# Layer 1's aggregation: fewer held windows, three dense tiles gathered earlier, windows picked in bf16 parts

## The diff under test

Blocked windows become 12, filled from the last 36 chunks; dense tiles become 27 a bucket, in three parts of nine. The first three dense tiles of every bucket hold its lowest `dst` rows, below node 2048; their row numbers are worked out in the short stage between the edge passes, the rows are stored a second time in `h1_low` by the first four quads of the dense layers, and GpSimd gathers them (`gather_early`) from quad 8 of that stage on, so that 24 gathers a bucket are left in Layer 1. 26 tiles are held, from row 9172 on, each as three bf16 parts that add up to the float32 value: one bf16 product with 384 columns picks all three, and VectorE adds the parts out of PSUM (`add_parts`), window by window, with two PSUM banks in turn, in place of ScalarE's copy. Spreads are two bf16 products a window. The weight matrices, `match` and the windows' reductions are put in a new order on VectorE, picks and dense products in a new order on TensorE. Several buffers are laid over ones that are free by then. Cut to its core:

```diff
-LEAD = 6
+LEAD = 8
...
-BLOCKED = 16
+BLOCKED = 12
 PER_WINDOW = 3
-DENSE_TILES = 24
+DENSE_TILES = 27
 BLOCKS = 3
-HELD_TILES = 34
+HELD_TILES = 26
+EARLY_TILES = 3
+LOW_QUADS = 4
...
+    h1_low = nc.dram_tensor("h1_low", [LOW_ROWS, F], FP32).ap()
...
+        if v == 1:
+            dve.wait_ge(pre_record_in, 16)
+            chain.link(nc.vector.tensor_scalar(
+                pre_code[:, :, :],
+                pre_record[:, :, :].rearrange("p b (j w) -> p b j w", w=2)[:, :, :, 0],
+                -1.0, 0.0, ALU.add, ALU.max))
+            chain.link(nc.vector.tensor_scalar(
+                pre_dst[:, :, :], pre_code[:, :, :], BUCKET.bit_length() - 1, None,
+                ALU.logical_shift_right))
+            nc.vector.tensor_scalar(pre_at[:, :, :], pre_dst[:, :, :], float(LOW_ROWS - 1),
+                                    0.0, ALU.min, ALU.max)
+            chain.link(nc.vector.tensor_scalar(pre_past[:, :, :], pre_dst[:, :, :],
+                                               -float(LOW_ROWS - 1), None, ALU.add))
+            chain.link(nc.vector.tensor_reduce(pre_over[:, :], pre_past[:, :, :],
+                                               axis=AX.XY, op=ALU.max))
+            nc.vector.tensor_tensor(crowd[:, :], crowd[:, :], pre_over[:, :], ALU.max)\
+                .then_inc(crowd_ready, 1)
...
+    def store_low(q):
+        if isinstance(q.c, int) and 0 <= q.c < LOW_QUADS:
+            sp.dma_start(quad_rows(h1_low, q, 0, 4, P), h1[q.h][:, :, :])\
+                .then_inc(low_stored[q.h], 16)
...
+        store_low(q.back(3))
...
-    quads(pool, add_bias)
+    def gather_early(b):
+        for j in range(EARLY_TILES):
+            pool.indirect_dma_start(
+                pre_rows[j][:, b, 0:F], None, h1_low,
+                bass.IndirectOffsetOnAxis(ap=pre_at[:, b, j:j + 1], axis=0),
+            ).then_inc(pre_in, 16)
+
+    each_quad = -(-NB // (NQ - LEAD))
+    for c in range(NQ):
+        add_bias(Quad(c, c % 2))
+        if c == LEAD:
+            for h in range(2):
+                pool.wait_ge(low_stored[h], 16 * (LOW_QUADS // 2))
+        if c >= LEAD:
+            for b in range(each_quad * (c - LEAD), min(each_quad * (c - LEAD + 1), NB)):
+                gather_early(b)
...
+        if isinstance(q.c, int) and 2 <= q.c < LOW_QUADS + 2:
+            dve.wait_ge(low_stored[q.h], 16 * (q.c // 2))
...
-held = tensor(ctx, "g_held", [P, HELD_TILES, F])
...
+held = tensor(ctx, "g_held", [P, HELD_TILES, 3, F], BF16)
+pick = [tensor(ctx, f"g_pick{e}", [P, PW, BLOCKS, P], BF16) for e in range(2)]
...
-pw = [bank(ctx, f"g_pw{e}", [P, PW, F]) for e in range(2)]
+pw = [bank(ctx, f"g_pw{j}", [P, 3, F]) for j in range(2)]
...
-            record[r][:, :, :].rearrange("p j w -> p (j w)"),
-            sorted_table[bass.ds(q.c * REGION + BLOCKED * P + r * (PT * P), PT * P), :]
+            record[r][:, 0:LIVE, :].rearrange("p j w -> p (j w)"),
+            sorted_table[bass.ds(q.c * REGION + (EARLY_TILES + r * LIVE) * P, LIVE * P), :]
             .rearrange("(p j) w -> p (j w)", p=P)).then_inc(record_in[r], 16)
+        sp.dma_start(
+            record[r][:, LIVE, :],
+            sorted_table[bass.ds(q.c * REGION, EARLY_TILES * P), :]
+            .rearrange("(p j) w -> p j w", p=P)[:, r, :]).then_inc(record_in[r], 16)
...
+        after(sp, held_ready, j)
...
-            for j in range(PT):
+            for j in range(LIVE):
...
-        nc.scalar.copy(win_row[e][:, :, 0:F], pw[e][:, :, :]).then_inc(rows_taken, 1)
...
+    for j in range(2):
+        act.wait_ge(held_in, 16 * (j + 1))
+        nc.scalar.copy(held[:, j * HP:(j + 1) * HP, 0, :], load_h).then_inc(high_ready, 1)
+        act.wait_ge(rest_ready, j + 1)
+        nc.scalar.copy(held[:, j * HP:(j + 1) * HP, 1, :], rest_h).then_inc(middle_ready, 1)
...
+            at = slice(r * PW + j, r * PW + j + 1)
+            nc.tensor.matmul(sp_[e][:, j, :], in_tile[q.h][:, at].to_broadcast([P, P]),
+                             ident_b[:, :], start=True, stop=False)
+            last = nc.tensor.matmul(sp_[e][:, j, :], of_tile[q.h][:, at].to_broadcast([P, P]),
+                                    ident_b[:, :], start=False, stop=True)
+        last.then_inc(spread, 1)
...
+    def pick_rows(q, r, j):
+
+        n, e = step(q, r), even(q, r)
+        tile = pe.value_load(win_tile[0:1, r * PW + j:r * PW + j + 1], min_val=0,
+                             max_val=HELD_TILES - BLOCKS)
+        if j == 0:
+            pe.wait_ge(pick_ready, n + 1)
+        after(pe, reduced, PW * n + j - 1)
...
-                sp_[e][:, j, :],
-                from_first[q.h][:, r * PW + j:r * PW + j + 1].to_broadcast([P, P]),
-                ident[:, :], start=True, stop=True)
...
-                    pw[e][:, j, :], pick[e][:, j, i, :],
-                    held[:, bass.ds(tile + i, 1), :].rearrange("p t f -> p (t f)"),
-                    start=(i == 0), stop=(i == BLOCKS - 1))
+                pw[j % 2][:, :, :].rearrange("p s f -> p (s f)"), pick[e][:, j, i, :],
+                held[:, bass.ds(tile + i, 1), :, :].rearrange("p t s f -> p (t s f)"),
+                start=(i == 0), stop=(i == BLOCKS - 1))
         last.then_inc(picked, 1)
...
+    def rows_of(q, r, j):
+        if j < LIVE:
+            return h_row[r][:, j, :]
+        return pre_rows[r][:, bass.ds(q.c, 1), :].rearrange("p k f -> p (k f)")
...
-        pe.wait_ge(rows_taken, n + 1)
         for j in range(PW):
+            pe.wait_ge(reduced, PW * n + j + 1)
...
-            pick_rows(q, r)
+            pick_rows(q, r, 0)
+            pick_rows(q, r, 1)
             sum_dense(q, r, 0)
+            pick_rows(q, r, 2)
+            sum_dense(q, r, 1)
+            pick_rows(q, r, 3)
+            sum_dense(q, r, 2)
             spread_nodes(*later(q, r))
-            sum_dense(q, r, 1)
-            sum_dense(q, r, 2)
             sum_windows(q, r)
...
+        chain.link(nc.vector.tensor_scalar(win_dst[:, :], win_dst[:, :], -float(FIRST_HELD),
+                                           0.0, ALU.add, ALU.max))
+        nc.vector.tensor_scalar(win_bits[1][:, :], win_dst[:, :], P - 1, None,
+                                ALU.bitwise_and)
+        chain.link(nc.vector.tensor_scalar(win_bits[2][:, :], win_dst[:, :], 2 ** 15 - P,
+                                           None, ALU.bitwise_and))
+        nc.vector.tensor_scalar(neg_lo[q.h][:, :], win_bits[0][:, :], -1.0, None, ALU.mult)
+        nc.vector.tensor_copy(in_tile[q.h][:, :], win_bits[1][:, :])
+        nc.vector.tensor_tensor(of_tile[q.h][:, :], win_bits[2][:, :], win_base[:, :],
                                 ALU.subtract).then_inc(win_unpacked, 1)
...
+    def add_parts(q, r, j):
+
+        n, e = step(q, r), even(q, r)
+        if j == 0:
+            after(dve, win_summed, n - 1)
+        dve.wait_ge(picked, PW * n + j + 1)
+        nc.vector.tensor_reduce(win_row[e][:, j, 0:F],
+                                pw[j % 2][:, :, :].rearrange("p s f -> p f s"),
+                                axis=AX.X, op=ALU.add).then_inc(reduced, 1)
...
+            if not outside(q):
+                add_parts(q, r, 0)
+                add_parts(q, r, 1)
             spread_weights(*later(q, r), 0)
+            if not outside(q):
+                add_parts(q, r, 2)
+            spread_weights(*later(q, r), 1)
+            if not outside(q):
+                add_parts(q, r, 3)
+            spread_weights(*later(q, r), 2)
             match(*later(q, r))
-            spread_weights(*later(q, r), 1)
-            spread_weights(*later(q, r), 2)
             unpack(q.back(-1), r)
...
+    for j in range(2):
+        dve.wait_ge(high_ready, j + 1)
+        nc.vector.tensor_tensor(rest_h, load_h, held[:, j * HP:(j + 1) * HP, 0, :],
+                                ALU.subtract).then_inc(rest_ready, 1)
+        dve.wait_ge(middle_ready, j + 1)
+        nc.vector.tensor_tensor(held[:, j * HP:(j + 1) * HP, 2, :], rest_h,
+                                held[:, j * HP:(j + 1) * HP, 1, :], ALU.subtract)\
+            .then_inc(held_ready, 1)
```

More of the change, by code:

```diff
@@ L193, in resnorm_gnn @@
         ew = tensor(top, "ew", [P, NU * TPU])
[L194 to L199, removed]
+        edge_room = tensor(top, "edge_room", [P, 3 * NU * TPU])
+        dist, dirs, slot = (edge_room[:, j * NU * TPU:(j + 1) * NU * TPU] for j in range(3))
+        aberr_room = tensor(top, "aberr_room", [P, max(VIEWS * NU * TPU, NB * (F + 1))])
+        aberr = aberr_room[:, 0:VIEWS * NU * TPU].rearrange("p (v m) -> p v m", v=VIEWS)
         slot_b = tensor(top, "slot_b", [P, NU * TPU], BF16)
@@ L1731, in _ @@
                         pool.wait_ge(a_stored[s], 16 * (NT // 2))
+        pre_rows = [tensor(top, f"pre_rows{j}", [P, NB, F + 1])[:, :, :] for j in range(EARLY_TILES - 1)]
+        pre_rows.append(aberr_room[:, 0:NB * (F + 1)].rearrange("p (b f) -> p b f", b=NB))
         with ExitStack() as both:
@@ L1861, in resnorm_gnn @@
                 h1_stored = [sem(ctx, f"h1_stored{h}") for h in range(2)]
```

(32 more changed lines are left out.)

146 lines of the change are left out of this document (82 added, 64 removed).

## The computation

```python
x = layernorm(x + L0(x, edges))           # four views, weights from distances, batch norm, MLP
h = relu(x @ W.T + b)                     # Layer 1, D = 128
deg = segment_sum(edge_weight, row)       # row = src, col = dst
deg = where(deg < 0.5, deg + 1, deg)
out = segment_sum((edge_weight / deg[row])[:, None] * h[col], row)
x = layernorm(x + out)
```

## Baseline

| | |
|---|---|
| median of three runs | 4717.03 us (4712.99 to 4722.71) |
| the profiled execution | 4726.99 us, span 4725.3 us |
| busy share of the span | PE 80%, PEld 71%, DVE 73%, ACT 55%, POOL 62% |
| granted TensorE clock, mean | 0.907 |
| DMA | 506.04 MB, mean 107 GB/s |
| chain that ended last | PE 34%: picks 12%, dense products 11%, window products 7%, spreads 4% |

### Profiler output for the unedited kernel

How to read it: one execution, slowest core, us unless ns; L and a number is a source line. 1 busy time by engine, 2 the same in 40 slices (tenths; PEclk the granted TensorE clock), 3 DMA queues, 4 the chain that set the end, 5 groups by cost and what they waited for, 6 DMA issues and landing times. The chain is left out here.

```text
span 4725.3 us, 114575 instructions
## 1 busy us (share of the span) xinstructions
PE 3796.6 (80%) x29047; PEld 3358.5 (71%) x29047; DVE 3453.0 (73%) x9711; ACT 2594.2 (55%) x6421; POOL 2924.6 (62%) x3003
## 2 busy tenths in 40 slices
PE   6577777777677771898888188799999999999999
PEld 4355555555555550888887077699999999999998
DVE  3888888888888888888888666556666666666665
ACT  3455555555555552676776034356666666666665
POOL 3677777777777771666665000077666666666664
PEclk9788888888888885999999599999999999999999
DMA  5344444444444441787887733332222222222222
GB/s 141 103 108 109 110 109 107 112 107 108 111 110 109 108 111 32 188 208 197 206 202 190 248 121 124 106 79 60 55 58 55 57 55 57 56 56 56 56 56 43
DMA packets 520212, 506.04 MB, mean 107 GB/s; under 512 B 294357, under 2 KB 419873, under 8 KB 520135
## 3 DMA queue, kind: packets, MB, share of 16 engines
q1 hardware_dynamic: 387286, 275.14, 20.7%
q0 software_dynamic: 95728, 195.53, 18.2%
q10 hardware_dynamic: 37121, 34.46, 2.3%
HBM read 335.96 MB, written 168.89 MB: 107 GB/s over the span
## 5 line engine op out<-in xcount | busy, mean ns | idle before, releaser
L2301 POOL DMA_INDIRECT g_h_row<-h_table,g_at_dst x1176 | 1116.1, 949 | 508.4 <-issue 314.4
L831 POOL DMA_INDIRECT w_src_row<-node_table,w_at_src x1099 | 1104.7, 1005 | 340.3 <-issue 287.1
L1513 PE MATMUL w_pw<-w_weighed,w_row_in 128*128 128x224 f32 x3140 | 627.0, 357 | 177.6 <-ACT w_weighed L1480 113.7
L1513 PEld LDWEIGHTS w_pw<-w_weighed,w_row_in 128*128 128x128 f32 x3140 | 584.7, 191 | 219.8 <-issue 176.9
L2510 DVE TENSOR_TENSOR g_pick<-g_sp,g_node_f 128x1536 f32<-128x1536 f32 x196 | 344.4, 1757 | 540.8 <-PE g_sp L2382 538.8
L1526 POOL DMA_INDIRECT w_row_in<-node_table,w_at_late x471 | 475.1, 1009 | 300.0 <-issue 134.4
L2398 PE MATMUL g_pw<-g_held,g_pick 128*128 x4704 | 611.2, 280 | 12.9 <-DMA g_held<-h_table 7.6
L2398 PEld LDWEIGHTS g_pw<-g_held,g_pick 128*128 128x128 f32 x4704 | 558.9, 192 | 49.1 <-issue 45.1
L2412 PE MATMUL g_ps<-g_h_row,g_same 128*128 128x129 f32 x4704 | 589.7, 275 | 0.0
L942 PE MATMUL w_pr<-ident_b,w_slots 128*56 128x128 bf16 x1570 | 169.0, 248 | 501.9 <-ACT w_apart L884 462.9
L2412 PEld LDWEIGHTS g_ps<-g_h_row,g_same 128*128 128x128 f32 x4704 | 556.4, 192 | 0.0
(11 more groups left out here) (306 smaller groups left out, 6524.5 us busy)
## 6 DMA issues: line engine op xcount, KB each, us to landing
gathered<-w_src_row SPq DMA_DIRECT2D x157, 462.0 KB
w_row_in<-gathered SPq DMA_DIRECT2D x157, 462.0 KB
aggT<-w_total SPq DMA_DIRECT2D x157, 224.0 KB
aggT<-w_zeros ACTq DMA_DIRECT2D x157, 159.5 KB
a_in<-aggT SPq DMA_DIRECT2D x50, 500.0 KB
a_again<-aggT SPq DMA_DIRECT2D x24, 1024.0 KB, 6.6
g_h_row<-h_table,g_at_dst POOLq DMA_INDIRECT x1176
w_src_row<-node_table,w_at_src POOLq DMA_INDIRECT x1099
```

The source lines that it names most:

```text
L831: pool.indirect_dma_start(src_row[q.h][:, k, :], None, node_table, bass.IndirectOffsetOnAxis(ap=at_src[q.h][:, k:k + 1], axis=0),).then_in ...
L1513: last = nc.tensor.matmul(pw[b % 4][:, :, :], row_in[s][:, b % 2 * TPU + k, 0:F], weighed[b % 4][:, k, :, :], start=(k == 0), stop=(k == T ...
L2301: pool.indirect_dma_start(h_row[r][:, j, 0:F], None, h1_table, bass.IndirectOffsetOnAxis(ap=at_dst[r][:, j:j + 1], axis=0),).then_inc(rows ...
```

## Timing with the edit

Change in run time: -2.8%.

The changed kernel takes 4585.4 us (median of 4 runs, 4581.8 to 4588.75) where the kernel before takes 4715.01 on the same chip: ratio 0.9724 (95% interval 0.9712 to 0.9736), 130 us less. The profiled execution took 4588.75, span 4587.1. Forecast were 4624, and 93 us less than the profiled execution before; the sign and the mechanism held, the gain is 45 us larger between the profiled executions (138.2). By medians it is 37 larger: the profiled execution before lies 12 above the median of its kernel, the one after 3.

What follows compares the result with a forecast made beforehand. TensorE bound the kernel in Layer 1, GpSimd 3.4 us a bucket under it. 49 x (31.0 - 33.36) = -115.6, + 17.4 + 3 + 2, gave -93: 4727 to 4634, forecast 4624 as median; range 4555 to 4705.

Steps and rivals of the forecast that it cites:

- the mechanism: Layer 1: the round trip between TensorE and VectorE sets the bucket, 31.0 us instead of 33.36, GpSimd's 29.95 just under it.
- 17.4 + 5: Up to the first pick: 17.4 us later by loads, copies and subtracts, plus 3 in dense layers and 2 before them.
- 115.6: Layer 1 buckets: 49 x (31.0 - 33.36), the time saved in the stage, in us.
- The plain steps: Layer 1: the two steps of a bucket in which no pick waits for a reduction, 9.12 us each.
- rival 3: Layer 1: VectorE becomes the bound, a reduction costing 1.0 instead of 0.57 us; 33.9 a bucket, 4766 us; chance 0.08.
- the long step: Layer 1, step after a bucket's first: pick 2 waits for reduction 0 behind VectorE's other work; 11.98 us.
- 36.75: Layer 1: clock loss charged to the stage, 0.75 us a bucket on the mean over 49 buckets.
- Rival 2: Layer 1: each bucket's gap brings 6.1 us at 1.2 GHz; bucket 33.2 us, 4732 in all; chance 0.10.
- the assumed share: Layer 1: half of the 2.8 us gaps end at the lower clock, each making the bucket 31.7 us.
- GpSimd itself hardly waits: Layer 1: what a part's gathers need comes some 10 us before GpSimd finishes the two parts between.
- Rival 1: Layer 1: GpSimd alone is the bound, 1176 gathers x 1.248 us; 4553 us in all; chance 0.15.

Runs made afterwards that it cites:

- Run 9: Changed kernel plus three unused VectorE operations of 0.37 us in the step after each bucket's first: 0.9881 of the kernel before the change.
- run 10: Changed kernel plus five unused VectorE operations (1.85 us) in the step after each bucket's first: 0.9986 of the kernel before the change.
- run 1: Changed kernel without the last gather of every part, 21 a bucket instead of 24, seventh row tile read twice: 0.9710 of the kernel before the change.
- run 5: Changed kernel with VectorE's windows' unpacking and normalisation each a step later, ScalarE's store behind its next weights, same work: 0.9707 of the kernel before the change.
- run 6: Changed kernel with windows' unpacking and normalisation each a step later on VectorE, and 21 gathers a bucket instead of 24: 0.9538 of the kernel before the change.
- run 8: Changed kernel with 21 gathers a bucket and all 49 buckets written out, no loop: 0.9633 of the kernel before the change, against 0.9710 with the loop.
- run 2: Changed kernel with bf16 parts added in PSUM by nine 128-column products a window, ScalarE copying, no VectorE reductions: 1.0287 of the kernel before the change.

## Afterwards

### Why the prediction was right, and where it was off

The span shrank by 138.2: 16.3 more up to the first pick (forecast 17.4 + 5) and 154.4 less from there to the last window sum (1634.8 to 1480.4; forecast 115.6).

**TensorE alone.** Three picks of 384 columns come 0.163 apart, not 0.19; a spread takes 0.056, not 0.085. Against that stands a pause of 0.4 between a step's first two picks, for which the profile names no releaser; the register load ahead of each window, which nothing hides once a pick is short, is the likely cause, but no run takes it out. The prediction had 0.055 for it. The plain steps came out at 9.08 where buckets are written out and 9.4 in the loop, forecast 9.12: errors of both signs, so that closeness is partly luck.

**VectorE.** The reduction takes 0.553 (mean of 588), forecast 0.57; rival 3 is out. Match 1.757 (1.70), closing a bucket 2.45 (2.55), the windows' unpacking 1.33 (1.60).

**The two together.** The place of the long step and its cause (pick 2 waits for a reduction) were right; it takes 11.26 instead of 11.98. Without the lost clock the bucket takes 29.95 on the mean ((1480.4 - 12.7) / 49, see below) instead of 30.2: 12 us over the stage.

**The clock: the term that was off most.** "That step leaves TensorE idle for 2.8 us in every bucket": it is 1.81. VectorE was through earlier (pick 2 starts 4.86 behind pick 0, not 5.42), and TensorE was ready later (3.16, not 2.60). Only 7 buckets lose the clock, by 1.81 each, 12.7 us instead of 36.75: 24 us, most of the 39 that the stage differs by. Run 9 shows that the assumed share belonged to the assumed length; the length was mis-sized. Rival 2 would have needed far more: even at 3.42 idle, run 10 stays just under the time before.

**GpSimd.** "GpSimd itself hardly waits" held, and runs 1, 5 and 6 show that its bound stands beside the round trip. Rival 1 took it for the only one: run 1 excludes that. Its floor was put at 29.95 by the cadence of the earlier trace rows; where it rules it is 30.4, since some gathers take 1.1 instead of 0.94: in run 5 these are 76 of 954, and each of them started while VectorE wrote a weight matrix. By the Trainium skill's SBUF — State Buffer, Who interferes with whom, VectorE's 27 weight matrices could have shut GpSimd out for 10 us a bucket. The trace shows nothing of that size: the changed kernel's gathers between 3200 and 4400 have a median of 0.944 us and a maximum of 1.135. Whether the weight matrices run in the two-port mode that the rule is about, no row says.

**Start and earlier stages.** The chain of load, copy and subtract came as laid out (copies 1.58, subtracts 1.89), from record loads of mostly 0.43 instead of 0.68: the first pick stands 15.5 us further behind the stage's start, forecast 17.4. The stage starts only 0.83 later than before (3064.85 to 3065.68), forecast 5, but that is no merit of the forecast's terms. Edge pass 2 and the dense layers, before and then after (columns as in the earlier trace rows):

```profile
1883.80:2598.80 715.00, 627.02 (x3140) 584.68 (x3140) 610.62 (x1574) 493.63 (x1885) 475.14 (x471) 0.99 0.79 199
2693.66:3064.85 371.19, 294.18 (x1666) 257.70 (x1666) 213.52 (x770) 144.67 (x253) 31.26 (x26) 0.96 0.38 117
```

```profile
1889.62:2593.53 703.91, 625.71 (x3140) 583.66 (x3140) 610.36 (x1574) 494.01 (x1885) 482.25 (x471) 0.99 0.78 202
2688.32:3065.68 377.36, 297.11 (x1666) 259.65 (x1666) 216.99 (x770) 145.03 (x253) 170.90 (x173) 0.95 0.46 144
```

The dense layers take 6.2 longer, forecast 3, and 377.1 to 383.6 in all thirteen traces with the change, against this one of before. So nine gathers a quad with the second store are not quite free; which of them costs it was not tried. The bias additions come 13.4 to 15.9 us apart in the quads with gathers, 12.6 to 15.4 before. The six operations between the edge passes make that stage 1.4 us longer (82.5 to 83.9, from its first constant to its flag), forecast 2. What hides both is edge pass 2, 11.1 shorter though the change alters none of its work, while edge pass 1 is 4.9 longer (1799.1 to 1804.0). The runs have pass 2 anywhere from 704 to 740 and pass 1 from 1797 to 1806, so neither difference can be put down to the change.

### What to carry to other kernels

When a bound is lowered onto another one of nearly the same height, relieving either alone shows nothing; only the pair of edits shows both, so try them in a two-by-two before calling something harmless. A gap in TensorE's work is to be sized from both sides, when the awaited result comes and when TensorE is ready for it: an error of 1 us here was worth 24 us through the clock. Splitting a wide product into narrow ones, to save another engine an addition, can cost TensorE more than the addition. And a total that comes out can hide two terms that don't (here 11 us less in one stage and 6 more in another), so take the stages one by one.

### What had not been expected of the hardware

- The same queue program runs 0.3 us a step slower inside a loop than written out: 36 us in 45 buckets (run 8).
- The clock can fall with no idle time above 0.7 us in the whole stage, behind 18 narrow products that kept TensorE busy for 2.5 of 3.1 us (run 2).
- A gather that starts during one of VectorE's float32 subtracts of 128 x 1664 takes 2.0 to 2.3 us instead of 0.94; all four at the start of the stage end 0.81 to 0.83 us behind the end of their subtract, as if they had been held up until then. The stage's scalar operations on 128 x 256 cost a gather at most 0.2 (1.1 instead of 0.94), and few of them (76 of 954 in run 5).
